# A vision tower with a mixture of experts: tokens sorted by expert, and fewer filling matmuls in the chain of the scan

**Trace summary.** The page is one execution under the profiler, slowest core; times in us unless marked ns, Lnnn a source line. Parts: engine busy times, 40 slices in busy tenths (PEclk is TensorE's granted clock), DMA queues, the critical chain, the costliest instruction groups (busy, mean ns, idle before and its releaser), DMA issues. The chain is left out here.

```text
span 11770.0 us, 254544 instructions
## 1 busy us (share of the span) xinstructions
PE 10738.0 (91%) x87568; PEld 6624.3 (56%) x87568; DVE 6264.1 (53%) x17573; ACT 3885.1 (33%) x7109; POOL 3213.6 (27%) x5969
## 2 busy tenths in 40 slices
PE   7999999968888888859989989989969999999999
PEld 5666666645555555536656656656644444444444
DVE  7888888856666666633333333333324444444444
ACT  4555555535555555511111111111102222222222
POOL 4655555535555555510100100100100000000000
PEclk9999999979999999969999999999989999999999
DMA  0000000000000000000000000000000000000000
GB/s 7 12 12 12 12 12 12 12 14 14 15 15 15 15 15 15 15 11 2 2 3 2 2 3 2 2 3 2 2 3 11 9 9 9 9 9 8 8 9 9
DMA packets 324801, 103.56 MB, mean 9 GB/s; under 512 B 301143, under 2 KB 324379, under 8 KB 324379
## 3 DMA queue, kind: packets, MB, share of 16 engines
q1 hardware_dynamic: 323708, 96.32, 3.5%
q10 hardware_dynamic: 672, 0.80, 0.0%
HBM read 57.60 MB, written 65.14 MB: 10 GB/s over the span
## 5 line engine op out<-in xcount | busy, mean ns | idle before, releaser
L642 POOL TENSOR_SCALAR k_rows<-kt,head_mask 64x196 f32<-64x196 f32 x3840 | 1691.8, 457 | 1289.3 <-ACT kt L520 1237.0
L1700 PE MATMUL e_bank<-e_xt,e_w 128*128 128x512 f32 x3136 | 1604.5, 641 | 0.0
L567 DVE TENSOR_REDUCE row_max<-bank 128x8 f32<-128x392 f32 x1024 | 576.1, 563 | 972.3 <-PE bank L446 960.7
L530 ACT COPY probs_t<-bank 128x512 f32<-128x512 f32 x1024 | 600.3, 586 | 1409.0 <-PE bank L457 1384.6
L446 PE MATMUL bank<-k_rows,q_rows 128*64 128x392 f32 x3840 | 1004.1, 547 | 4.7 <-POOL k_rows L642 4.5
L1700 PEld LDWEIGHTS e_bank<-e_xt,e_w 128*128 128x128 f32 x3136 | 558.9, 196 | 788.4 <-issue 786.2
L1748 DVE TENSOR_SCALAR e_hid<-e_bank 128x512 f32<-128x512 f32 x784 | 538.2, 689 | 780.2 <-PE e_bank L1700 761.9
L470 PE MATMUL bank<-v_blk,probs_t 128*64 128x18 f32 x16384 | 925.5, 214 | 1.7 <-DVE oa L593 1.7
L470 PEld LDWEIGHTS bank<-v_blk,probs_t 128*64 128x64 f32 x16384 | 823.5, 138 | 169.2 <-issue 160.2
L1746 ACT ACTIVATE e_hid<-e_bank 128x512 f32<-128x512 f32 x784 | 468.2, 597 | 1275.0 <-PE e_bank L1700 1275.0
L1719 PE MATMUL e_bank<-e_hid,e_w 128*64 128x512 f32 x3136 | 869.1, 633 | 0.0
(11 more groups left out here) (363 smaller groups left out, 18467.3 us busy)
## 6 DMA issues: line engine op xcount, KB each, us to landing
first<-xo SPq DMA_DIRECT2D x256, 49.0 KB
xa<-shifted_in SPq DMA_DIRECT2D x256, 49.0 KB
second<-xo SPq DMA_DIRECT2D x256, 49.0 KB
e_xg<-x_tokens SPq DMA_DIRECT2D x98, 128.0 KB, 2.2
out<-e_res SPq DMA_DIRECT2D x98, 128.0 KB, 2.0
x_tokens<-second SPq DMA_DIRECT2D x112, 85.8 KB
shifted_in<-first SPq DMA_DIRECT2D x112, 36.8 KB
shifted_in<-first SPq DMA_DIRECT2D x16, 224.0 KB
```

The costliest lines, as they stand in the source:

```text
L530: nc.scalar.copy(probs_t[:, p % 2, :, :].rearrange("p a b -> p (a b)"), ps_pt[p % 2][:, :]).then_inc(pt_ready, 1)
L567: nc.vector.tensor_reduce(row_max[:, p % 2, :], s, AX.X, ALU.max).then_inc(max_ready, 1)
L642: i = nc.gpsimd.tensor_scalar(rows_of(group)[0:C, u, windows, h, :], src_k, head_mask[:, h:h + 1], 1.0, ALU.mult, ALU.mult)
L1700: nc.tensor.matmul(ps_h[n % 4][:, :], w1[:, e, half * P:(half + 1) * P], xt[:, u, :], start=True, stop=True).then_inc(h_psum, 1)
```

**Timings so far.**

- time, median of 3 runs: 11771.95 us (11771.74 to 11774.95)
- time of the profiled execution: 11771.69 us
- its span: 11770.0 us
- mean granted clock of TensorE: 0.95 of full speed
- busy: TensorE, weight loads, VectorE, ScalarE, GpSimd: 10738.0, 6624.3, 6264.1, 3885.1, 3213.6 us
- first matmul of the experts at: 8838.9 us
- last matmul of the experts at: 11764.5 us
- a set's load and store by DMA, issue to landing: 2.2 and 2.0 us

**Computes.**

```python
logits = x @ gate_w + gate_b
probs = softmax(logits); idx = argmax(probs); prb = probs[idx]
pos = (cumsum(one_hot(idx), axis=0) * one_hot(idx)).sum(-1) - 1     # place among the expert's own tokens
kept = pos < C                                                       # C = ceil(1.25 * T / E) = 7840
buf = zeros((E, C, D)).at[idx, where(kept, pos, C)].set(x, mode='drop')
hmid = relu(einsum('ecd,edf->ecf', buf, w1) + b1)                    # D = 64, F = 256
ybuf = einsum('ecf,efd->ecd', hmid, w2) + b2
y = ybuf[idx, minimum(pos, C - 1)] * (prb * kept)                    # then nan_to_num
out = h + y
```

**Patch.**

`experts` is replaced by three stages that run one after the other. `route` goes over 49 groups of 1024 tokens: it normalizes, picks an expert per token, counts, sorts each tile of 128 tokens by expert with a matmul by a permutation, and stores the sorted rows in DRAM; it leaves a table of where each expert's tokens begin in each tile. `experts` goes over 128 groups of 512 seats (8 experts with 8192 seats each): VectorE looks up the sorted row of each seat three groups ahead, GpSimd gathers the rows with indirect DMAs (4 per group, 128 rows of 256 bytes each), and TensorE runs that one expert. `combine` goes over 49 groups, gathers each token's answer (8 indirect DMAs per group), weighs it and adds the token. In the scan three of the four fillings of a token are taken out.

```diff
 L2_LIMIT = 1e12
 TOKENS = B * T
-TILES = 4
-SIZE = TILES * P
-SETS = TOKENS // SIZE
+RT = 8
+ROUTES = TOKENS // (RT * P)
+TILES = ROUTES * RT
+PER = 4
+REGION = 8192
+ORDER_AT = 8
 E = 8
 CAPACITY = -(-5 * TOKENS // (4 * E))
-K1 = C + E + 1
...
@@ -1131,8 +1133,6 @@
                     if n == 0:
                         keep_busy(ps_pred, 384)
                         need(pe, h0_ready, g + 1)
-                    if n:
-                        keep_busy(ps_dp, 128)
                     for half, bank in enumerate(h_banks):
                         if n == 0:
...
                     if n:
                         mm(ps_hr[:, 0:F], gk[:, :], dh[:, :], start=True, stop=True).then_inc(hr_psum, 1)
-                    keep_busy(ps_dp, 128)
                     for at, (half, (r, j, b)) in enumerate((h, image) for h in range(2) for image in images()):
...
                     last.then_inc(dpab_psum, 1)
                     mm(ps_lr[0:C, P:P + B], dp[:, :], columns(ident[:, :], n), start=True, stop=True).then_inc(dpt_psum, 1)
-                    keep_busy(ps_da, 128)
                     need(pe, dp_pad_ready, q + 1)
...
-def experts(nc, V, x, out):
...
+def route(nc, V, x, sorted_rows, table):
...
+        def pe_idle(pe):
+            nc.tensor.matmul(ps_idle[:, :], ident[:, :], still[:, :], start=True, stop=True)
...
+        def pe_count(pe, turn):
+            need(pe, pick.sem, turn.g * pick.per + 7)
+            rows = [t[:, :, :].rearrange("p t e -> p (t e)") for t in (choice, choice, less)]
+            for part, (what, row) in enumerate(zip((upto, ones, ones), rows)):
+                i = nc.tensor.matmul(ps_count[:, part * RT * E:(part + 1) * RT * E], what[:, :], row, start=True, stop=True)
+            i.then_inc(count_psum, 1)
+        def pe_sort(pe, turn):
+            u, g = turn.odd, turn.g
+            need(pe, packed_ready, g - 1)
+            for t in range(RT):
+                if t % 2 == 0:
+                    need(pe, moved_ready, g * RT + (t + 2))
+                i = nc.tensor.matmul(ps_sorted[u][:, t * C:(t + 1) * C], moved[:, u, t, :], xn[:, turn.r, t, :], start=True, stop=True)
+            i.then_inc(sorted_psum, 1)
...
+        def dve_center(dve, turn):
+            u, g, c = turn.odd, turn.g, norm
             c.start(g)
+            dve.wait_ge(x_in[u], turn.half * 16 + 16)
             c.did(red(s[:, :], xg[:, u, :, :], AX.X, ALU.add))
             c.wait(dve)
             c.did(ts(m[:, :], s[:, :], 1.0 / C, None, ALU.mult))
             c.wait(dve)
...
+        def dve_pick(dve, turn):
+            u, g, c = turn.odd, turn.g, pick
             c.start(g)
             dve.wait_ge(logit_psum, g + 1)
+            c.did(red(top[:, :], by_tile(ps_logits[u]), AX.X, ALU.max))
             c.wait(dve)
+            c.did(tt(z[:, :, :], by_tile(ps_logits[u]), on_tiles(top[:, :], E), ALU.subtract))
             c.wait(dve)
             c.did(ts(eq[:, :, :], z[:, :, :], 0.0, None, ALU.is_equal))
             c.wait(dve)
+            c.did(tt(ranked[:, :, :], eq[:, :, :], rank[:, :, :], ALU.mult))
             c.wait(dve)
+            c.did(red(first[:, :], ranked[:, :, :], AX.X, ALU.max))
...
+        def dve_sit(dve, turn):
+            u, g, c = turn.odd, turn.g, sit
             c.start(g)
             dve.wait_ge(count_psum, g + 1)
+            upto_here, in_tile, less_here = [by_tile(ps_count, part) for part in range(3)]
+            c.did(nc.vector.tensor_copy(taken[:, :, :], less_here))
+            c.did(nc.vector.tensor_copy(sums[0][:, 4:, :], in_tile))
+            c.wait(dve)
+            c.did(tt(rise[:, :, :], upto_here, taken[:, :, :], ALU.add))
+            for i in range(3):
+                back = 1 << i
+                c.did(tt(sums[i + 1][:, 4:, :], sums[i][:, 4:, :], sums[i][:, 4 - back:4 + RT - back, :], ALU.add))
+                if i == 0:
+                    c.wait(dve)
+                    c.did(tt(own[:, :, :], rise[:, :, :], choice[:, :, :], ALU.mult))
+                if i == 1:
+                    after(dve, moved_ready, (g - 1) * RT)
+                    c.did(red(order[:, u, :], own[:, :, :], AX.X, ALU.add))
                 c.wait(dve)
+            assert c.n == ORDER_AT
+            c.did(tt(prior[:, 1:, :], sums[3][:, 4:, :], prior[:, 0:1, :].broadcast_to([P, RT, E]), ALU.add))
             c.wait(dve)
+            c.did(tt(place[:, :, :], upto_here, prior[:, 0:RT, :], ALU.add))
+            c.did(nc.vector.tensor_copy(tiles_of(starts[:, :, :], turn), prior[:, 0:RT, :]))
+            c.did(tt(tiles_of(offset[:, :, :], turn), taken[:, :, :], prior[:, 0:RT, :], ALU.subtract))
             c.wait(dve)
+            c.did(nc.vector.tensor_copy(prior[:, 0, :], prior[:, RT, :]))
+            c.did(stt(out=seat[:, :, :], in0=place[:, :, :], scalar=float(CAPACITY), in1=region[:, :, :], op0=ALU.min, op1=ALU.add))
+            c.did(stt(out=own[:, :, :], in0=place[:, :, :], scalar=float(CAPACITY), in1=choice[:, :, :], op0=ALU.is_le, op1=ALU.mult))
             c.wait(dve)
+            c.did(tt(seat[:, :, :], seat[:, :, :], choice[:, :, :], ALU.mult))
+            c.did(red(kept[:, :], own[:, :, :], AX.X, ALU.add))
+            c.wait(dve)
+            c.did(red(slot[:, :], seat[:, :, :], AX.X, ALU.add))
+            c.did(tt(weight[:, bass.ds(g, 1), :].rearrange("p g t -> p (g t)"), kept[:, :], share[:, :], ALU.mult))
+            c.wait(dve)
+            c.did(nc.vector.tensor_copy(slots[:, bass.ds(g, 1), :].rearrange("p g t -> p (g t)"), slot[:, :]))
             c.end()
...
+        def pool_norm(pool, turn):
+            u, g = turn.odd, turn.g
+            after(pool, xn_ready, g)
+            pool.wait_ge(norm.sem, g * norm.per + 5)
+            nc.gpsimd.tensor_tensor(rstd[:, :], var[:, :], neghalf[:, :], ALU.pow).then_inc(rstd_ready, 1)
+            pool.wait_ge(rstd_ready, g + 1)
+            after(pool, sorted_psum, g - 3)
+            settle(pool)
+            nc.gpsimd.tensor_tensor(xn[:, turn.r, :, :], xc[:, u, :, :], on_tiles(rstd[:, :], C), ALU.mult).then_inc(xn_ready, 1)
+        def pool_move(pool, turn):
+            u, g = turn.odd, turn.g
+            need(pool, sit.sem, g * sit.per + ORDER_AT)
+            need(pool, sorted_psum, g - 1)
+            for t in range(RT):
+                nc.gpsimd.tensor_scalar(moved[:, u, t, :], column[:, :], order[:, u, t:t + 1], None, ALU.is_equal).then_inc(moved_ready, 1)
...
+                def step(pe, turn):
+                    if left(turn, 1):
+                        pe_xt(pe, turn.on(1))
+                        pe_idle(pe)
+                        pe_logits(pe, turn.on(1))
+                    pe_count(pe, turn)
+                    pe_idle(pe)
+                    if left(turn, -1):
+                        pe_sort(pe, turn.on(-1))
+                    pe_idle(pe)
+                steps(pe, step)
+                pe_sort(pe, at(ROUTES - 1))
...
+                def step(dve, turn):
+                    if left(turn, 2):
+                        dve_center(dve, turn.on(2))
+                    dve_pick(dve, turn)
+                    if left(turn, 2):
+                        dve_var(dve, turn.on(2))
+                    dve_share(dve, turn)
+                    dve_sit(dve, turn)
+                steps(dve, step)
...
+def experts(nc, sorted_rows, answers, table, weights):
...
+        def dve_find(dve, e, turn):
+            r, g, c = turn.r, turn.g, find
             c.start(g)
+            if known(turn) and g % per_expert < 4:
+                after(dve, find.sem, (g - 3) * find.per)
+                c.did(ts(seat[:, r, :], seat_rows[:, :], float(g % per_expert * P * PER), None, ALU.add))
+            else:
+                dve.wait_ge(find.sem, (g - 3) * find.per)
+                c.did(ts(seat[:, r, :], seat[:, r, :], float(4 * P * PER), None, ALU.add))
+            c.wait(dve)
+            for t in range(PER):
+                c.did(stt(out=skipped[:, t, :], in0=base[:, e, :], scalar=seat[:, r, t:t + 1], in1=jump[:, e, 1:],
+                          op0=ALU.is_le, op1=ALU.mult, accum_out=sums[:, t:t + 1]))
+            c.wait(dve)
+            c.did(stt(out=row[:, :], in0=seat[:, r, :], scalar=float(RT), in1=sums[:, :], op0=ALU.mult, op1=ALU.add))
+            c.wait(dve)
+            c.did(ts(row[:, :], row[:, :], jump[:, e, 0:1], None, ALU.add))
+            c.wait(dve)
+            c.did(ts(row[:, :], row[:, :], float(TOKENS - 1), None, ALU.min))
+            c.end()
+            c.wait(dve)
+            after(dve, rows_in[r], turn.quad * 16 * PER)
+            nc.vector.tensor_copy(index[:, r, :], row[:, :]).then_inc(index_ready, 1)
+        def pool_gather(pool, turn):
+            r, g = turn.r, turn.g
+            pool.wait_ge(index_ready, g + 1)
+            after(pool, xt_psum, g - 3)
+            settle(pool)
+            for t in range(PER):
+                nc.gpsimd.indirect_dma_start(rows[:, r, t, :], None, sorted_rows, bass.IndirectOffsetOnAxis(ap=index[:, r, t:t + 1], axis=0),
```

(248 more changed lines are left out.)

543 lines of the change are left out of this document (297 added, 246 removed).

**Effect.** The kernel now needs 6.2% less time.

The kernel takes 11,040.08 us (median of 4 runs, 11,037.17 to 11,048.01) against 11,771.85 us before: a ratio of 0.938, 95% interval 0.9366 to 0.9394, or 732 us less. The prediction was 10,700 us, in a range of 10,430 to 11,200 us.

The account below looks back on a forecast made before the run. TensorE was taken to bound the old experts' part, 2932 us; route 570, experts 770, combine 515 and stage ends 30 make 1885 us, saving 1047 us, plus 45 us in the scan: likeliest 10,700 us, range 10,430 to 11,200 us.

Parts of the forecast that it names:

- five terms: Forecast parts: route 570 us, experts 770 us, combine 515 us, stage ends 30 us, and 45 us saved in the scan.
- route: New part's first stage: 11 us per group, 49 times, and 30 us for the ends, 570 us.
- 30 us for stage ends: New part: 30 us for stage ends, added to route, experts and combine to make 1885 us.
- The scan: Scan: fillings partly lie in TensorE's way; removing them saves 0.2 us for each of 224 tokens, 45 us, at clock 0.95.
- The rival, that the clock falls: Scan: missing fillings let the clock fall, making half of each token's matmuls dearer, taking back several hundred us; no separate chance.
- Experts: the first failed term: Experts' stage: four gathers of 1.3 us on GpSimd, so 6 us per group, 770 us.
- Combine: the second failed term: Last stage: eight gathers per group, 10.5 us, 515 us in all.
- The rival: Experts and combine: a gather holds GpSimd 3 us, the part lasts 3310 us, kernel ends near 12,105 us; chance of slower 0.06.

**Why the prediction held, and which of its terms missed.**

The prediction said: the experts' part is bound by TensorE, which computes eight experts for each token; three stages that compute one replace it and save about 1047 us; with the scan the kernel ends near 10,700 us. It saved 732 us. The direction, and TensorE as the bound of the old experts' part, were right, and 11,040 us lies in the range of 10,430 to 11,200 us. But two of the five terms were too small, together by some 410 us in the profiled execution (992 against 770 and 704 against 515); route and 30 us for stage ends were set 38 us too high. Both misses went the same way, and the time came out 340 us above the likeliest: the width of the range held it, not the sum. (The old part, taken as 2932 us, lasted 2931.1 us.)

- **Main cause of the gain.** TensorE, the bound, now computes one expert per token in place of eight. It had been busy 2564 of 2570 us in the experts' part. From the scan's last prediction matmul to the end its busy time fell from 2958 to 1490 us, and that stretch from 3085.7 to 2402.7 us. With the scan's filling matmuls (whose results nobody reads) put back, the kernel took 11,068 us against 11,768 us for the kernel before in the same session, so the sorted experts bring about 700 us of the gain.
- **The scan.** It was predicted that three fillings less per token give 0.2 us for each of 224 tokens, 45 us, while the clock holds. The scan is 47 us shorter at the same granted clock of 0.95. With the fillings put back the scan was 46 us longer again; the whole kernel grew by 28 us, as other parts were some 20 us shorter in that run. The rival, that the clock falls, did not come.
- **Route** (normalizing, choosing and sorting). 570 us predicted, 562 us measured.
- **Experts: the first failed term.** The prediction took 6 us per group of 512 seats, 770 us, set by four gathers of 1.3 us on GpSimd, with TensorE below them at 2 us for the hidden matmuls and 2.5 us for the rest. That is TensorE's price at a clock of 0.96. What failed is the clock, and with it the bound: the stage ran at 0.50 throughout, hidden matmuls took 3.62 us, outputs 3.52 us, TensorE had next to no idle time and waited only 0.5 us for gathered rows between 9400 and 10,200 us, and 128 groups took 992 us. The prediction had named the clock as a risk for the scan and not for the stage where TensorE's work gets thinner. With four filling matmuls added per group the clock rose to about 0.87 and the kernel became 54 us faster although TensorE had more to do. The stage then took 949 us, and TensorE waited for gathered rows, 82.8 us between 9400 and 10,200 us. With the gathers' addresses made neighbouring as well, the clock was 0.99, the stage 776 us, and the kernel 10,808 us. So two limits lay close together: TensorE at half clock at 7.7 us per group, and scattered gathers a little below it, at 7.4 us.
- **Combine: the second failed term.** The stage that fetches each token's answer was priced as eight gathers per group, 10.5 us, 515 us. The 1.3 us by which a gather holds GpSimd was right (0.99 us and 0.3 us to the next). What failed is that GpSimd's issue would be the bound: the rows lie scattered over the eight experts' regions of the answers, one packet of a gather kept a DMA engine 0.72 us, the engines were 93% busy, and the stage took 704 us. With neighbouring rows, and only the addresses changed, a packet took 0.054 us, the stage 550 us, and the kernel 161 us less. The 35 us left over the 515 are mostly on GpSimd: its gathers started 1.38 us apart there, as some held it up to 1.56 us. The load of the tokens, which VectorE seemed to wait for, was no cause: started two groups earlier, the stage took 689 us, no less than in a run that left it alone, and the wait went to the store. With load and store in 2 KB rows the stage took 676 us, and a gather packet still took 0.73 us.
- **The rival.** A gather that holds GpSimd 3 us would, by the prediction's sum, have made the kernel slower; from one gather to the next it was 1.3 us.

The Trainium skill's page "DMA: Bandwidth & Descriptors", section "Anatomy of one DMA — SWDGE (gpsimd) path", fits a DMA from GpSimd as 2.0 us plus bytes / 436e3. An estimate by this fit for the 32 KB of a gather is 2.08 us. The gathers of neighbouring rows, with a median of 2.4 us to landing, come near it; those of scattered rows, with 13.9 us in combine and 4.1 us in the experts, do not; for them the measured times stand.

Left open: what about the addresses costs so much (the distance of the eight regions, 2 MB each, or the scatter as such) was not tried, nor a layout that keeps each token with its own answer and the rows near each other. In the experts the neighbouring rows were also the same 8192 for all eight experts, and were not tried without the filling matmuls; in the kernel after, the clock stayed at 0.50 from 9560 to 9740 us although the gathers there landed after 2.7 us, so cheap gathers alone did not raise it. That both bounds lifted together would bring the kernel near 10,650 us (10,808 less 161) is a sum, not a run.

**What to carry to other kernels.**

When work is cut from the engine that bounds a stage, price what is left at the clock that the new, thinner work will be granted, and look at the granted clock of each stage and not at its mean. A gather has two prices: the issuing engine's, 1.3 to 1.4 us here, and the DMA engines', which depended on where the rows lie; a stage of scattered gathers may be bound by the second. Where an engine waits for a load while the DMA engines are nearly always busy (93% here), the load may be only one of many in the queue; here, starting it earlier only moved the wait.

**What the runs showed of the hardware.**

- The granted clock fell to 0.50 as TensorE ran out of work between route and experts, and stayed there to the end of the stage, from 9400 us on with TensorE shown busy almost without a gap. Windows of the kernel after around that point (start and end, length, busy us and instructions of TensorE, its weight loads, VectorE, ScalarE and GpSimd, granted clock, DMA share, GB/s):

```profile
9310.00:9320.00 10.00, 7.80 (x48) 5.92 (x47) 6.91 (x38) 0.84 (x2) 4.74 (x8) 0.94 0.07 27
9320.00:9330.00 10.00, 6.08 (x24) 4.94 (x23) 9.72 (x16) 0.59 (x1) 9.81 (x7) 0.67 0.07 26
9330.00:9340.00 10.00, 2.05 (x8) 1.70 (x8) 4.08 (x4) 0.59 (x1) 4.57 (x5) 0.50 0.07 26
9340.00:9350.00 10.00, 0.00 (x0) 0.00 (x0) 9.44 (x40) 0.00 (x0) 4.78 (x4) 0.50 0.07 9
...
9400.00:9550.00 150.00, 150.00 (x479) 107.29 (x478) 71.01 (x277) 35.05 (x60) 81.83 (x80) 0.50 0.57 35
```

 0.50 is the lower of the two levels, 1.2 GHz. The Trainium skill's page "TensorE: Matmul & The Clock Gate", section "What's actually happening", says that the throttled state is the default and that activity releases it. The fall as the work ran out agrees. A busy row in the records alone did not bring the clock back here; four more matmuls of 256 columns per group did in part (0.87), and with neighbouring rows almost fully (0.99).
- A 32 KB gather of the last stage landed after 2.4 us (median) with neighbouring rows and after 13.9 us with scattered ones, at 0.054 and 0.72 us of a DMA engine's time per packet.
- A share of busy DMA engines says little by itself: in the experts it was 0.28 in one stretch and 0.58 in the next at the same pace.
